# Splitting the first activation load by token range, and taking the V tiles in another order

## What was changed

The x_all load is split. GpSimd's queue gets Wv first, then the own tokens of each block (16 transfers of 128 x 1024), then the halo of each block (16 transfers of 128 x 512), with semaphores of their own (`sx`, `sh`). The V tiles run in the order 4 to 11 (own tokens), then 0 to 3 (halo); the first waits for Wv and the own tokens, tile 0 for the halo. The two PSUM buffers alternate by the place in the order. The barriers now look at `sx` and `sh` too.

```diff
         @block.gpsimd
         def _(g):
-            inc(g.dma_start(abv(x_bf_o, KC * TK), x_all[:, :]), "sg", 16)
             for k in range(KC):
                 inc(g.dma_start(abv(wvres_o + 512 * k, 512), wv_ks[k, :, :]), "sg", 16)
-        wv_ld = cnt["sg"]
+            for k in range(KC):
+                inc(g.dma_start(abv(x_bf_o + k * TK + HALO, T),
+                                x_all[:, k * TK + HALO:(k + 1) * TK]), "sx", 16)
+        own_ld = cnt["sx"]
+        wv_only = cnt["sg"]
+
+        @block.gpsimd
+        def _(g):
+            for k in range(KC):
+                inc(g.dma_start(abv(x_bf_o + k * TK, HALO),
+                                x_all[:, k * TK:k * TK + HALO]), "sh", 16)
+        halo_ld = cnt["sh"]
...
-            for j in range(NKT):
+            vt_order = list(range(4, NKT)) + list(range(4))
+            for jj, j in enumerate(vt_order):
                 @block.tensor
-                def _(t, j=j):
-                    if j == 0:
-                        t.wait_ge(sg, wv_ld)
-                    if j >= 2:
-                        t.wait_ge(vv, vt_ev[j - 2])
-                    ps = psV[j % 2]
+                def _(t, j=j, jj=jj):
+                    if jj == 0:
+                        t.wait_ge(sg, wv_only)
+                        t.wait_ge(sx, own_ld)
+                    if j < 4 and jj == len(vt_order) - 4:
+                        t.wait_ge(sh, halo_ld)
+                    if jj >= 2:
+                        t.wait_ge(vv, vt_ev[vt_order[jj - 2]])
+                    ps = psV[jj % 2]
...
```

More of the change, by code:

```diff
@@ L92, in build_nc @@
         wo = ctx.enter_context(nc.semaphore("wo"))
+        sx = ctx.enter_context(nc.semaphore("sx"))
+        sh = ctx.enter_context(nc.semaphore("sh"))
         sems = {"sg": sg, "sq": sq, "tm": tm, "vv": vv, "ss": ss, "so": so,
-                "we": we, "wo": wo}
+                "we": we, "wo": wo, "sx": sx, "sh": sh}
         cnt = {k: 0 for k in sems}
@@ L172, in _ @@
                 @block.vector
-                def _(v, j=j):
+                def _(v, j=j, jj=jj):
                     v.wait_ge(tm, vt_mm[j])
-                    vt_ev[j] = inc(v.tensor_copy(abv(vT_o + 512 * j, 512), psV[j % 2][:, :]), "vv")
+                    vt_ev[j] = inc(v.tensor_copy(abv(vT_o + 512 * j, 512), psV[jj % 2][:, :]), "vv")
             def proj(noc, wsrc, rhs_off, rhs_stride, rhs_base, ntt, out_kind, out_off):
```

## The computation

```python
q = x @ Wq; k = x @ Wk; v = x @ Wv              # 2048 -> 2048, 512, 512
scores = q @ k.T / 128, kept where i-512 < j <= i; probs = softmax(scores)
x = layernorm(x + (probs @ v) @ Wo)
g = x @ ((Wg - 128) * sg).T; u = x @ ((Wu - 128) * su).T
x = layernorm(x + (silu(g) * u) @ ((Wd - 128) * sd).T)
```

## The kernel as it stood

| | |
|---|---|
| time, median of 2 runs | 2469.78 us (2455.72 and 2483.84) |
| the profiled execution: time / span of the slowest core | 2451.89 / 2450.2 us |
| spans of the 8 cores | 2436.3 to 2450.2 us |
| TensorE matmul busy | 2084.4 us (85%) |
| VectorE / ScalarE / GpSimd busy | 19% / 14% / 5% |
| mean granted TensorE clock of the slowest core | 0.911 |
| chain that ended last | PE 81%, DVE 7%, issue 4%, another core or an unknown queue 3%, DMA 2% |

### Its profile

One profiled execution on the slowest core, in us unless ns is written; L12 is line 12 of the kernel. 1 busy time (PEld: TensorE's weight loads), 2 busy tenths in 40 slices (PEclk: granted clock), 3 DMA queues, 4 the chain that ended last, 5 costly groups with the idle time before them and its releaser, 6 DMA issues.

```text
span 2450.2 us, 24190 instructions; the slowest of 8 cores (2436.3 to 2450.2 us)
## 1 busy us (share of the span) xinstructions
PE 2084.4 (85%) x9624; PEld 928.8 (38%) x9624; DVE 471.2 (19%) x800; ACT 337.5 (14%) x606; POOL 113.0 (5%) x217
## 2 busy tenths in 40 slices
PE   0689766666998199999999999999999999999970
PEld 0334344444441044444443444444444443444310
DVE  0111156666110701010110000001010100000015
ACT  0000055555003311101010000001101010000030
POOL 1000000000000000000000000000000000000000
PEclk9999956566999599999999999999999999999985
DMA  9344200000330064434342333244444331333003
GB/s 231 45 69 69 59 15 1 1 1 1 61 60 0 6 114 76 79 70 85 69 85 51 58 65 69 55 83 81 74 75 80 70 68 24 63 69 69 18 0 137
DMA packets 34084, 147.70 MB, mean 60 GB/s; under 512 B 4147, under 2 KB 6325, under 8 KB 29366
## 3 DMA queue, kind: packets, MB, share of 16 engines
q0 software_dynamic: 30800, 127.94, 29.2%
q1 hardware_dynamic: 3174, 18.20, 2.2%
HBM read 265.66 MB, written 8.39 MB: 112 GB/s over the span
## 4 chain that ended last, share of the span: by engine, by line
PE 81%; DVE 7%; issue 4%; another core or an unknown queue 3%; DMA 2%; ACT 1%; DVEq 0%; ACTq 0%; POOL 0%; POOLq 0%; SPq 0%
PE psD L753 18%; PE psG L643 18%; PE psU L651 18%; PE psQ L202 5%; PE psW L435 4%; PE pT L323 3%; PE psD L749 3%; PE psS L495 2%; PE psS L469 2%; PE pv L336 2%; DVE S_sb L558 1%; DVE Dm_sb L364 1%; DVE S_sb L563 1%; PE psQ L211 1%
## 5 line engine op out<-in xcount | busy, mean ns | idle before, releaser
L643 PE MATMUL psG<-ab 128*128 128x512 bf16 x2048 | 455.0, 380 | 50.0 <-DMA ab<-wu_is 48.0
L753 PE MATMUL psD<-ab 128*128 128x512 bf16 x2048 | 454.6, 380 | 0.0
L651 PE MATMUL psU<-ab 128*128 128x512 bf16 x2048 | 452.5, 379 | 0.0
L643 PEld LDWEIGHTS psG<-ab 128*128 128x128 bf16 x2048 | 200.9, 98 | 295.1 <-issue 55.4
L753 PEld LDWEIGHTS psD<-ab 128*128 128x128 bf16 x2048 | 195.5, 98 | 276.4 <-issue 50.7
L651 PEld LDWEIGHTS psU<-ab 128*128 128x128 bf16 x2048 | 200.4, 98 | 241.7
L663 DVE SCALAR_TENSOR_TENSOR ab<-psU,scl_sb,sq_sb 128x512 bf16<-128x512 f32 x128 | 90.2, 746 | 811.8 <-PE psU L651 797.1
L678 ACT ACTIVATE sq_sb<-psG,scl_sb 128x512 f32<-128x512 f32 x128 | 88.0, 687 | 774.6 <-PE psG L643 774.5
L323 PE MATMUL pT<-Dm_sb,ab 128*128 128x128 bf16 x640 | 81.1, 283 | 99.3 <-DVE Dm_sb L364 72.8
L763 DVE SCALAR_TENSOR_TENSOR S_sb<-psD,scl_sb,S_sb 128x1024 f32<-128x1024 f32 x32 | 41.1, 1284 | 479.8 <-PE psD L753 479.8
L202 PE MATMUL psQ<-ab 128*128 128x512 bf16 x512 | 113.4, 384 | 8.2 <-DMA ab<-wq_os 8.1
(11 more groups left out here) (71 smaller groups left out, 942.8 us busy)
## 6 DMA issues: line engine op xcount, KB each, us to landing
ab<-wg_is POOLq DMA_DIRECT2D x64, 512.0 KB, 5.1
ab<-wu_is POOLq DMA_DIRECT2D x64, 512.0 KB, 7.1
ab<-wd_os POOLq DMA_DIRECT2D x32, 1024.0 KB, 7.9
ab<-wq_os POOLq DMA_DIRECT2D x16, 512.0 KB, 5.8
ab<-wo_os POOLq DMA_DIRECT2D x16, 512.0 KB, 5.7
y<-S_sb SPq DMA_DIRECT2D x16, 512.0 KB, 6.3
ab<-x_all POOLq DMA_DIRECT2D x1, 6144.0 KB, 65.1
ab<-wv_ks POOLq DMA_DIRECT2D x16, 128.0 KB, 67.1
```

The costliest lines, as they stand in the source:

```text
L643: last = t.matmul(psG[i % 2][:, 512 * tt:512 * tt + 512], abv(wgu_o + 4096 * (i % 2) + 128 * k, 128), abv(y1_o + 1024 * k + 512 * tt, 512) ...
L651: last = t.matmul(psU[i % 2][:, 512 * tt:512 * tt + 512], abv(wgu_o + 4096 * (i % 2) + 2048 + 128 * k, 128), abv(y1_o + 1024 * k + 512 * t ...
L753: last = t.matmul(psD[o % 2][:, 512 * tt:512 * tt + 512], abv(wd_o + 4096 * (o % 2) + 128 * i, 128), abv(h_o + 1024 * i + 512 * tt, 512), ...
```

## Timing with the edit

The edit saved 0.61% of the run time.

The kernel after takes 2436.1 us (median of 11 runs), against 2450.95 us for the kernel before (median of 10): 15 us less, ratio 0.9939, 95% interval 0.9927 to 0.9951. In some executions of most of these kernels one half of the chip, or both, had a lower granted clock and the time was up to 330 us longer; the ratios, and all times from here on, leave these out (the kernel after then has a median of 2435.6 us).

A forecast was written before the change was run, and what follows sets the result against it. The start was taken as bound by DMA, with TensorE the chain afterwards: 13.6 us for the halo less about 1.5 us for smaller pieces, so 12 us off 2451.9 and 2455.7, giving 2444 us, range 2430 to 2468.

The forecast's parts named there:

- The main cause: At the start, TensorE idles until 80.4 us behind busy DMA engines; moving the halo behind the release starts it near 68.5 us.
- an earlier start: From the first V matmul on, everything after it was to shift earlier by the same amount.
- the term that was sized wrong: In the x_all load, the halo's 2.10 MB moved behind the first matmul's release, priced at 154 GB/s: 13.6 us gained.
- The charge for smaller pieces: In the own-token load, 2 KB pieces instead of long rows cost 5%, about 1.5 us; 31 more issues stay hidden.
- The terms called unchanged: After the start, the halo lands near 82 us, before own V tiles end about 98 us; the Wq wait stays.
- the Wq wait: After the V tiles, TensorE waits 7.08 us for the first Wq slab, whose load is issued only then; claimed to stay.
- The stated way to the other side: In the own-token load, pieces halve the rate (27 us becomes 54): first matmul about 94 us, kernel about 2467 us.

## Review

### Why the prediction was right, and where its sum was not

**The direction and the range held.** 2444 us with 2430 to 2468, 12 us less than before, was forecast; 2436.1 us, 15 us less, was measured. The main cause is the one named. TensorE's first matmul waits on the DMA engines (98% busy until 80 us), a third of x_all was moved behind the point that releases it, and on the mean of the eight cores it came at 71.7 us instead of 81.0. The forecast passed an earlier start on 1 to 1, and that held: with the first V tile waiting for the halo as well, and the rest of the change kept, the first matmul came 13.0 us later than in the kernel after and the mean of the cores' spans was 13.3 us longer. So 9 us of the 15 are the earlier start. With only the two barrier waits of the change taken out, and the start still 8.8 us early, the kernel measured 0.9946 of before (0.9934 to 0.9959), a gain of 10 to 16 us, and the mean span was 10.8 us shorter.

**The halo was priced as if all of it went behind the release.** The forecast took 2.10 MB at 154 GB/s, 13.6 us, for a first matmul near 68.5 us on the profiled core; it came at 73.1. The trace had only 1.45 MB of the halo still to land then (1.11 MB from 73 to 80 us, 0.34 MB after). The other 0.65 MB went ahead of the last own tokens, 4 us at the 160 GB/s of that stretch. This is the term that was sized wrong: the forecast took the queue to finish the own tokens before it touched the halo. The sixteen DMA engines that serve it don't finish together. The end of the same load shows it: over the five microseconds from 80 to 85 us, the share of the engines that the queue kept busy fell from 84% to 64, 35, 21 and 5%.

**The charge for smaller pieces was about right, and left out the first stretch.** Taken was 5% on the own tokens, 1.5 us. With the residual's load held back in both kernels, 2 KB pieces moved 3.14 MB from 20 to 40 us where long rows moved 3.37 (mean core), 7% less; between the kernels before and after themselves no such difference shows from 40 to 65 us (3.95 against 3.94 MB in GpSimd's queue on the profiled core). Not in the forecast is what happened in the first 40 us: GpSimd's queue, now beginning with 1 KB pieces of Wv, moved 0.06 MB in 20 us where the long rows of x_all had moved 1.11 MB, and 1.65 instead of 2.36 MB by 40 us, because SyncE's 66 KB packets took the engines. SyncE's queue was done earlier, but not by as much: written and cast bytes counted as read, both queues together took in 13.0 MB by 40 us before (8.26 + 2 x 2.36) and 11.8 MB after (8.50 + 2 x 1.65). The end won some of it back. From 40 us to the first matmul the queue had 6.03 MB to move before, at 150 GB/s, and 5.29 MB after, at 160. The 0.74 MB less are 4.9 us at 150 GB/s and the better rate is 2.2 us, together the 7.3 measured on this core to within 0.2 us. Part of the better rate is the missing tail: from 73 to 80 us the queue moved 133 GB/s before, as the last of Wv ran out, and 159 after, with the halo behind.

**The terms called unchanged were.** The V tiles had no gap for the halo, the own-token tiles lasting until 102.6 us and the halo landing near 85; the Wq wait was 6.75 us (7.08); the kernel before with only its V tiles in the new order measured 1.0005 of before (0.9996 to 1.0013). The stated way to the other side, own tokens at half their rate, did not occur.

**A term was missing.** The forecast let everything behind the start shift as it was. But the barrier between K and attention waits for every semaphore that has moved, so two new ones put two more waits on each engine. With these waits alone added to the kernel before, attention took 304.8 us instead of 312.0 on the mean core; taken out of the kernel after, it went back from 305.8 to 311.5. Of the eight kernels measured, all four with them had 305 to 307 us at a granted clock of 0.65 to 0.67, all four without 310 to 312 us at 0.62 to 0.64. Over all executions the mean of the cores' spans fell by 5.0 us (4 to 6) with the waits alone, by 10.8 us with the change without the waits, and by 15.3 to 15.8 us with both, so the two parts add up to the whole. How much of the 5 us reaches the slowest core, and so the time, is known less well: with the waits alone the time was 0.9992 of before (0.9978 to 1.0005). Why the waits do it is open. That 12 us forecast came so near to 15 measured is in part luck, as two errors partly cancel: the start was too good by 3 us, and the attention was left out.

### What to carry to other kernels

A load that is split so that the first consumer waits for less gains only what is really still in flight when it is released: read the bytes per queue up to that moment, and look at what the other queues move then. Here 8.4 MB that nobody read for 600 us delayed the start by 24 us, more than the split gained. And when a small edit moves the time by more than its own stretch, compare stage by stage on all cores: here the side effect of two new semaphores at a barrier was a third of the gain.

### What the runs showed of the hardware that was not expected

- Two queues on the same sixteen engines don't share by bytes. With 66 KB packets in one and 1 KB ones in the other the shares in the first 20 us were 5.64 and 0.06 MB; with 25 KB ones they were 4.19 and 1.11 MB. From 20 to 25 us the first case had 26 packets of each. The Trainium skill's "DMA: Bandwidth & Descriptors", section "Issuing engines are not separate DMA queues", says that what different engines issue ends up on the same 16 DMA engines; the 24 us by which the start came earlier without SyncE's load agree.
- Small pieces queued one behind the other cost little at 2 KB written: 157 against 168 GB/s from 20 to 40 us with no large load beside them (mean core). A complete load of all inputs in pieces ended 3.7 us later than one in long rows with the other queue beside it.
- Attention, with TensorE changing between its two clock levels all the time (median score matmul 631 ns, shortest 376), runs 6 us (2%) shorter or longer with two waits more or fewer ahead of it, at granted clocks of 0.65 to 0.67 against 0.62 to 0.64. The mean span over all executions moves by 5.0 us with it. What sets it is open.
- One core can be off by more than that: with the split, core 5 needed 314.9 us for attention at a granted clock of 0.61 where the other seven had 303.5 to 305.4 at 0.66 or 0.67, and it is the slowest core that makes the time.
